# A selective scan in groups of four states: the next chunk's y begun one step later on TensorE, and one decay made one step earlier on ScalarE

## The chip, the core and the metric

The kernel runs on one core of a Trainium2 chip. The core has five engines that work side by side and wait for one another by semaphores: TensorE (PE) multiplies matrices into PSUM, VectorE (DVE) and ScalarE (ACT) read and write both memories, GpSimd (POOL) works on SBUF, SyncE (SP) starts transfers. Each engine takes its instructions in the order in which they are written. The metric is the time of the whole program on the device in microseconds; less is better.

## What is computed

The reference is a small vision tower for 16 images of 36 patches and a class token (592 tokens of 192 features): patch embedding and layer norm, a mixer that runs a selective scan forwards and backwards, and a mixture of eight experts. The change lies in the scan:

```python
def step(h, inp):
    dt_t, B_t, C_t, u_t = inp
    dA = jnp.exp(dt_t[:, :, None] * A)
    h = dA * h + (dt_t * u_t)[:, :, None] * B_t[:, None, :]
    y = (h * C_t[:, None, :]).sum(-1)
    return (h, y)
_, ys = jax.lax.scan(step, h0, (tm(dt), tm(Bm), tm(Cm), tm(u)))
y = jnp.transpose(ys, (1, 0, 2)) + u * Dp
```

Each channel carries 16 states. A state decays by `dA`, is driven by `dt * u * B`, and its product with `C` is added into `y`, which begins as `u * D`.

## The kernel before

The 2 x 192 channels of the two directions are three chunks of 128 partitions; the 592 tokens lie along the free dimension. For one chunk and one state, one VectorE instruction runs the recurrence over all tokens (a decay of zero at each image's first token parts the images). With 16 states and three chunks there are 48 such scans. They are done in twelve groups g of four states j = 0 to 3; four groups make a chunk, so that the chunk changes in groups 4 and 8. The order of the work is written out by hand for each engine; all loops are unrolled.

For each state the rows of B and C must stand on all 128 partitions. PE broadcasts them with a selector matrix (`bcast`, L1003): B of state 0 and 2 into PSUM banks 2 and 3, B of state 1 into 4 and 5, and B of state 3 and all four rows of C, one after another, into banks 6 and 7, from where ScalarE copies them to SBUF before PE may write the next (`copy_C` L539, `copy_B` L545). I call these broadcasts B0 to B3 and C0 to C3, and the copies by the same names. In each group:

- ScalarE makes the four decays (`decay`, L529: an exponential of the step size times a constant, into `dA0` to `dA2`, and into banks 4 and 5 for state 3) and the five copies.
- VectorE multiplies B0, B1 and B2 in place by `dt * u` (`drive`, L769) and runs the four scans (`scan`, L775), in the order drive 0, drive 1, scan 0, scan 1, drive 2, scan 2, scan 3.
- GpSimd multiplies the four states by the copied C (`weigh_by_C`, L398), and B3 by `dt * u` (`weigh_by_B`, L405). Behind groups 5 and 9 it also multiplies the finished y of a chunk by its gate (L427, L430, L431).
- PE adds the four products to y in PSUM banks 0 and 1, by a multiplication with the identity (`add_to_y`, L1024): those of states 1, 2 and 3 in the next group, that of state 0 in its own. At the start of a chunk it begins y with `u * D` (`begin_y`, L1031), which overwrites the banks, so that ScalarE must have copied the finished y of the chunk before to SBUF (`copy_y`, L551). That copy waits for all four additions of the last group of its chunk.

In a group that changes the chunk, PE's order is: B1, C0, the addition of product 1 of the group before, B3, of product 2, B2, C1, of product 3, then `begin_y`, the addition of product 0, C2, the next group's B0, and C3. On ScalarE a group runs: decay 0, decay 1, copy C0, decay 2, copy B3, copy C1, decay 3, the copy of y where there is one, copy C2, copy C3.

In group 0 and 1, behind the fourth scan, VectorE also makes the step sizes of the second and third chunk and their products with u (`step_size`, L751).

Of the kernel before, what the change touches and what calls it, by code (L numbers as in the profile page):

```python
# [46 lines left out]
QUADS = NS // 4  # L47
GROUPS = CC * QUADS
# [25 lines left out]
def vit_mamba_moe(nc, a):  # L74
    with ExitStack() as ctx:
# [390 lines left out]
        def _(act):  # L466
# [62 lines left out]
            def decay(g, j):  # L529
                c, n = divmod(4 * g + j, NS)  # L530
                if g > 0:
                    act.wait_ge(s_scan[j], g)
                src, dst = img(dt[:, c, :], 1, SEQ), dA[j][:] if j < 3 else across(MAIN[1])
                if j == 3:
                    act.wait_ge(s_scan[1], g + 1)
                    nc.scalar.activation(img(dst, 0, 1), zcol[:].rearrange("p (i o) -> p i o", o=1), ACT.Copy)
                nc.scalar.activation(img(dst, 1, SEQ), src, ACT.Exp, scale=negA[:, 4 * g + j:4 * g + j + 1]).then_inc(s_dA[j], 1)  # L537

            def copy_C(g, j):  # L539
                act.wait_ge(s_C[j], g + 1)  # L540
                if g > 0:
                    act.wait_ge(s_hc[j], g)
                nc.scalar.activation(Cs[j][:], across(COPIED), ACT.Copy).then_inc(s_Cs[j], 1)  # L543
# [7 lines left out]
            def copy_y(c):  # L551
# [4 lines left out]
                    act.wait_ge(s_gate, c)  # L556
                nc.scalar.activation(split(ysb), halves(0), ACT.Copy, scale=0.5).then_inc(s_ysb, 1)

            for g in range(GROUPS):
                if g % QUADS == 0:  # L560
                    act.wait_ge(s_dt, g // QUADS + 1)
                decay(g, 0)
                decay(g, 1)
                copy_C(g, 0)
                decay(g, 2)
                if g == 0:
                    log1p_exp(1)
                    log1p_exp(2)
                    act.wait_ge(s_lg, CC)
                copy_B(g)  # L570
                copy_C(g, 1)
                decay(g, 3)
                if g % QUADS == 0 and g > 0:
                    copy_y(g // QUADS - 1)
                copy_C(g, 2)
                copy_C(g, 3)
            act.preload_act_table_set("exp_and_others")

# [336 lines left out]
        def _(pe):  # L915
# [99 lines left out]
            def copied_C(g, j):  # L1015
                if j == 1:
                    pe.wait_ge(s_Bs, g + 1)
                elif j > 1:
                    pe.wait_ge(s_Cs[j - 1], g + 1)
                elif g > 0:  # L1020
                    pe.wait_ge(s_Cs[3], g)
                bcast(COPIED, cparts, 4 * g + j, s_C[j])
# [23 lines left out]
            for g in range(GROUPS):  # L1046
                if g > 0:
                    pe.wait_ge(s_scan[3], g)
                main_B(g, 1)
                copied_C(g, 0)  # L1050
                if g > 0:
                    add_to_y(g - 1, 1)
                copied_B(g)
                if g > 0:
                    add_to_y(g - 1, 2)
                pe.wait_ge(s_scan[0], g + 1)
                main_B(g, 2)
                copied_C(g, 1)
                if g > 0:
                    add_to_y(g - 1, 3)  # L1060
                if g % QUADS == 0:
                    if g > 0:
                        pe.wait_ge(s_ysb, g // QUADS)
                    begin_y(g // QUADS)
                add_to_y(g, 0)
                copied_C(g, 2)
                if g < GROUPS - 1:
                    pe.wait_ge(s_scan[2], g + 1)
                    main_B(g + 1, 0)
                copied_C(g, 3)  # L1070
            add_to_y(GROUPS - 1, 1)
            pe.wait_ge(s_oc, 1)
            pe.wait_ge(s_gate, 3)
# [213 lines left out]
```

## Time and profile before

| | before |
|---|---|
| median of 3 runs | 268.32 us (268.3 to 268.52) |
| profiled execution | 268.83 us |
| span in its profile | 267.0 us |
| mean granted clock of TensorE | 0.963 |
| busy: PE, DVE, ACT, POOL | 84%, 61%, 45%, 51% |
| the scan's eleven intervals from copy to copy of C2 | 96.70 us, from 66.58 to 163.28 |

The span is the time from the first to the last instruction of the profiled execution; that execution's own time is 1.83 us more. Busy shares are means over stages that differ much: the front of the program is the embedding and the projections, the scan fills roughly the span from 56 to 165 us, the experts follow. In the rows, a line number is that of the kernel, `out<-in` names the tensors, and the brackets give how long the engine was idle ahead of the instruction and what it waited for. Copies of C show as `Cs<-ps` on L543, decays as `dA<-mix,negA` or `ps<-mix,negA` on L537, broadcasts on L1005 (`cparts` for C, `bparts` for B), additions on L1027, the beginning of y on L1033, the copy of y as `xc<-ps` on L557, and the copy of B3 as `th<-ps` on L549. A row of a timeline that ends in x2 or x4 merges neighbours of one kind.

### The profile page before, as it was taken

What the parts mean: (1) busy time and instruction counts of PE and PEld (TensorE: products, weight loads), DVE (VectorE), ACT (ScalarE), POOL (GpSimd) and SP (SyncE); (2) the same over time, 40 slices, a digit from 0 to 9 for tenths busy, and PEclk for the clock granted to TensorE, in tenths of its full rate; (3) what the DMA queues carried; (4) which work ended last, traced back from release to release, by engine and by line L of the source; (5) the groups of instructions that cost most, each with busy time, mean ns of one, the idle gap of its engine ahead of it and who ended that gap; (6) DMA issues with size and microseconds to landing.
All of it is one profiled execution on the core that took longest, in us unless ns stands there. A gap on an engine that the chain in (4) does not pass through costs nothing.

```text
span 267.0 us, 3627 instructions
## 1 busy us (share of the span) xinstructions
PE 223.7 (84%) x1256; PEld 150.2 (56%) x1277; DVE 162.8 (61%) x264; ACT 120.6 (45%) x215; POOL 135.2 (51%) x113
## 2 busy tenths in 40 slices
PE   8998898667777877888768788997899999799970
PEld 4954455324434444545435345765467999699960
DVE  0097598977899986899869875174734323033320
ACT  0100389744775685667756766302123422122220
POOL 3022007514888895999858999112000154444453
PEclk9999999675999999999999999999999999999995
DMA  7999200000000000000000000002000266746522
GB/s 243 348 224 372 71 1 0 0 0 1 2 0 0 0 1 0 2 0 1 0 1 2 0 0 0 2 0 68 1 2 8 112 192 183 214 127 206 140 23 28
DMA packets 9338, 17.22 MB, mean 64 GB/s; under 512 B 2377, under 2 KB 6057, under 8 KB 9225
## 3 DMA queue, kind: packets, MB, share of 16 engines
q1 hardware_dynamic: 5433, 14.44, 16.3%
q0 software_dynamic: 2304, 1.09, 3.4%
q10 hardware_dynamic: 1584, 1.48, 2.0%
q8 instruction: 9, 0.15, 0.2%
q14 instruction: 8, 0.07, 0.1%
HBM read 15.19 MB, written 1.81 MB: 64 GB/s over the span
## 4 chain that ended last, share of the span: by engine, by line
PE 62%; ACT 15%; DVE 9%; issue 6%; DMA 4%; POOL 2%; SPq 0%; ACTq 0%; DVEq 0%; POOLq 0%
PE ps L1027 13%; PE ps L1005 7%; PE ps L922 7%; PE ps L1184 7%; PE ps L1162 7%; ACT dA L537 6%; ACT Cs L543 5%; PE ps L1131 4%; PE ps L1169 4%; PE ps L930 4%; DMA w<-W_dram 3%; DVE xc L729 3%; PE ps L1033 2%; DMA out_dram<-ye,destu 1%; PE ps L939 1%
## 5 line engine op out<-in xcount | busy, mean ns | idle before, releaser
L782 DVE TENSOR_TENSOR_SCAN xT<-dA,ps 128x592 f32<-128x592 f32 x36 | 48.6, 1377 | 3.1 <-issue 1.3
L543 ACT ACTIVATE Cs<-ps 128x592 f32<-128x592 f32 x48 | 31.7, 660 | 39.1 <-PE ps L1005 39.1
L403 POOL TENSOR_TENSOR xT<-xT,Cs 128x592 f32<-128x592 f32 x24 | 35.1, 1483 | 12.5 <-issue 9.6
L403 POOL TENSOR_TENSOR hc<-xT,Cs 128x592 f32<-128x592 f32 x24 | 34.4, 1435 | 12.6 <-DVE xT L782 12.5
L457 POOL DMA_INDIRECT out_dram<-ye,destu x16 | 25.5, 1594 | 24.0 <-DMA out_dram<-ye,destu 13.0
L773 DVE TENSOR_TENSOR ps<-mix,ps 128x592 f32<-128x592 f32 x36 | 27.0, 770 | 9.7 <-PE ps L1005 9.5
L922 PE MATMUL ps<-idle 128*128 128x512 bf16 x103 | 30.7, 423 | 2.4 <-DVE idle L648 1.2
L1005 PE MATMUL ps<-cparts,sel 96*128 96x512 bf16 x96 | 20.4, 294 | 12.7 <-ACT Cs L543 10.3
L1027 PE MATMUL ps<-hc,ident 128*128 128x296 f32 x96 | 29.8, 435 | 1.0 <-POOL hc L403 1.0
L906 DVE SCALAR_TENSOR_TENSOR Cs<-dA,ps 128x352 f32<-128x352 f32 x16 | 8.3, 518 | 36.0 <-ACT dA L611 36.0
L1027 PE MATMUL ps<-xT,ident 128*128 128x296 f32 x96 | 29.6, 431 | 0.0
L1005 PE MATMUL ps<-bparts,sel 96*128 96x512 bf16 x96 | 20.4, 294 | 9.8 <-ACT Cs L543 4.9
L537 ACT ACTIVATE dA<-mix,negA 128x576 f32<-128x576 f32 x36 | 26.4, 766 | 1.1 <-DVE mix L754 1.1
L1184 PE MATMUL ps<-w,act 128*88 128x192 f32 x128 | 22.4, 330 | 0.0
L922 PEld LDWEIGHTS ps<-idle 128*128 128x128 bf16 x124 | 12.8, 106 | 16.9 <-issue 6.4
L1162 PE MATMUL ps<-mix,w 128*128 128x176 f32 x128 | 20.8, 315 | 1.7 <-DMA w<-W_dram 1.7
L1027 PEld LDWEIGHTS ps<-hc,ident 128*128 128x128 f32 x96 | 17.7, 196 | 7.6 <-POOL hc L403 1.7
L1162 PEld LDWEIGHTS ps<-mix,w 128*128 128x128 f32 x128 | 19.4, 190 | 2.6 <-DMA w<-W_dram 2.0
L1184 PEld LDWEIGHTS ps<-w,act 128*88 128x88 f32 x128 | 19.5, 157 | 1.8 <-issue 1.2
L1005 PEld LDWEIGHTS ps<-cparts,sel 96*128 96x128 bf16 x96 | 6.7, 98 | 24.3 <-ACT Cs L543 17.4
L1027 PEld LDWEIGHTS ps<-xT,ident 128*128 128x128 f32 x96 | 16.4, 190 | 6.0 <-issue 0.4
L1005 PEld LDWEIGHTS ps<-bparts,sel 96*128 96x128 bf16 x96 | 6.6, 97 | 22.4 <-ACT Cs L543 10.4
(176 smaller groups left out, 336.6 us busy)
## 6 DMA issues: line engine op xcount, KB each, us to landing
w<-W_dram SPq DMA_DIRECT2D x8, 768.0 KB, 5.1
w<-W_dram SPq DMA_DIRECT2D x8, 384.0 KB, 3.2
xT<-xT_dram SPq DMA_DIRECT2D x6, 320.0 KB, 4.9
sel<-sel_dram SPq DMA_DIRECT2D x1, 1152.0 KB, 15.7
tokW<-tokW_dram ACTq DMA_DIRECT2D x6, 96.0 KB, 5.7
base<-base_dram SPq DMA_DIRECT2D x1, 480.0 KB, 8.3
w<-w_dram ACTq DMA_DIRECT2D x1, 438.0 KB, 12.4
out_dram<-h SPq DMA_DIRECT2D x4, 96.0 KB
```

The costliest lines, as they stand in the source:

```text
L403: nc.gpsimd.tensor_tensor(hc[j], hs[j], Cs[j][:], ALU.mult).then_inc(s_hc[j], 1)
L457: pool.indirect_dma_start(out=a["out"], out_offset=bass.IndirectOffsetOnAxis(ap=destu[:, k * E + e:k * E + e + 1], axis=0), in_=ye[e % 2][ ...
L537: nc.scalar.activation(img(dst, 1, SEQ), src, ACT.Exp, scale=negA[:, 4 * g + j:4 * g + j + 1]).then_inc(s_dA[j], 1)
L543: nc.scalar.activation(Cs[j][:], across(COPIED), ACT.Copy).then_inc(s_Cs[j], 1)
L773: V.tensor_tensor(main, du[:, g // QUADS, :], main, ALU.mult).then_inc(s_dbu[j], 1)
L782: V.tensor_tensor_scan(hs[j], decayed, driven, 0.0, ALU.mult, ALU.add).then_inc(s_scan[j], 1)
L922: mm(ps[:, bank, :], idle[:, 0:P], idle[:], start=True, stop=True)
L930: last = mm(ps[:, t, 0:D], xT[:, k, t * P:(t + 1) * P], tokW[:, k, :], start=k == 0, stop=k == PK - 1)
L1005: last = mm(ps[:, bank + lo // 512, 0:hi - lo], sel[:, n, :], parts[:, lo:hi], start=True, stop=True)
L1027: last = mm(ps[:, h, 0:HALF], ident[:], hc[j][:, h * HALF:(h + 1) * HALF], start=False, stop=False, skip_group_check=True)
L1162: mm(out(q, half), w1s[i][:, half * H + q * P:half * H + (q + 1) * P], mine(xgM), start=half == 0, stop=False, skip_group_check=True)
L1184: last = mm(ps[0:CAP, 4 + 2 * k + i, 0:D], act_t[i][:, q, k * CAP:(k + 1) * CAP], w2s[i][:, q, :], start=q == 0, stop=q == HC - 1)
```

## The change

On TensorE, in groups 4 and 8, `begin_y` and the addition of product 0 leave their place behind the addition of product 3. `begin_y` now comes at the end of the group, behind C3, and the addition of product 0 comes in the next group, behind its C0. On ScalarE, in every group, decay 0 of the next group comes ahead of the copy of C3 instead of behind it, and the copy of y comes behind the copy of C2 instead of ahead of it. The number of instructions stays.

```diff
@@ scalar engine
+            act.wait_ge(s_dt, 1)
+            decay(0, 0)
             for g in range(GROUPS):
-                if g % QUADS == 0:
-                    act.wait_ge(s_dt, g // QUADS + 1)
-                decay(g, 0)
                 decay(g, 1)
                 copy_C(g, 0)
                 decay(g, 2)
...
                 copy_B(g)
                 copy_C(g, 1)
                 decay(g, 3)
+                copy_C(g, 2)
                 if g % QUADS == 0 and g > 0:
                     copy_y(g // QUADS - 1)
-                copy_C(g, 2)
+                if g < GROUPS - 1:
+                    if (g + 1) % QUADS == 0:
+                        act.wait_ge(s_dt, (g + 1) // QUADS + 1)
+                    decay(g + 1, 0)
                 copy_C(g, 3)
@@ tensor engine
                 main_B(g, 1)
                 copied_C(g, 0)
+                if g > 1 and g % QUADS == 1:
+                    add_to_y(g - 1, 0)
                 if g > 0:
                     add_to_y(g - 1, 1)
                 copied_B(g)
...
                 if g > 0:
                     add_to_y(g - 1, 3)
-                if g % QUADS == 0:
-                    if g > 0:
-                        pe.wait_ge(s_ysb, g // QUADS)
-                    begin_y(g // QUADS)
-                add_to_y(g, 0)
+                fresh = g % QUADS == 0
+                if g == 0:
+                    begin_y(0)
+                if g == 0 or not fresh:
+                    add_to_y(g, 0)
                 copied_C(g, 2)
                 if g < GROUPS - 1:
                     pe.wait_ge(s_scan[2], g + 1)
                     main_B(g + 1, 0)
                 copied_C(g, 3)
+                if fresh and g > 0:
+                    pe.wait_ge(s_ysb, g // QUADS)
+                    begin_y(g // QUADS)
```

TensorE in group 4 before, from the addition of product 3 on (a broadcast is two rows of 512 and 80 columns; `mix` is `u * D`, `xT` the product of state 3, `hc0` that of state 0):

```order
L1027 MATMUL ps<-xT,ident 128x296 [waits hC_ready3]
L1027 MATMUL ps<-xT,ident 128x296
L1033 MATMUL ps<-mix,ident 128x296 [waits y_copied]
L1033 MATMUL ps<-mix,ident 128x296
L1027 MATMUL ps<-hc0,ident 128x296 [waits hC_ready0]
L1027 MATMUL ps<-hc0,ident 128x296
L1005 MATMUL ps<-cparts,sel 128x512 [waits C_copied1]
L1005 MATMUL ps<-cparts,sel 128x80
L1005 MATMUL ps<-bparts,sel 128x512 [waits scan_done2]
L1005 MATMUL ps<-bparts,sel 128x80
L1005 MATMUL ps<-cparts,sel 128x512 [waits C_copied2]
L1005 MATMUL ps<-cparts,sel 128x80
```

The same place in the changed kernel, whose lines are numbered three higher:

```order
L1030 MATMUL ps<-xT,ident 128x296 [waits hC_ready3]
L1030 MATMUL ps<-xT,ident 128x296
L1008 MATMUL ps<-cparts,sel 128x512 [waits C_copied1]
L1008 MATMUL ps<-cparts,sel 128x80
L1008 MATMUL ps<-bparts,sel 128x512 [waits scan_done2]
L1008 MATMUL ps<-bparts,sel 128x80
L1008 MATMUL ps<-cparts,sel 128x512 [waits C_copied2]
L1008 MATMUL ps<-cparts,sel 128x80
L1036 MATMUL ps<-mix,ident 128x296 [waits y_copied]
L1036 MATMUL ps<-mix,ident 128x296
L1008 MATMUL ps<-bparts,sel 128x512 [waits scan_done3]
L1008 MATMUL ps<-bparts,sel 128x80
```

C2, B0 and C3 now stand ahead of the row that waits for the copied y, and B1 stands right behind the new y; the addition of `hc0` has left the piece.

ScalarE in group 4 before, from decay 3 on (`xc` is the copied y, `Cs2` and `Cs3` the copied C, `dA0` and `dA1` decays of the next group):

```order
L537 ACTIVATE ps<-mix,negA 128x16x36
L557 ACTIVATE xc<-ps 128x592 [waits hC_summed2,hC_summed3,hC_summed1,hC_summed0]
L543 ACTIVATE Cs2<-ps 128x592 [waits hC_ready2,C_in_psum2]
L543 ACTIVATE Cs3<-ps 128x592 [waits hC_ready3,C_in_psum3]
L537 ACTIVATE dA0<-mix,negA 128x16x36 [waits scan_done0]
L537 ACTIVATE dA1<-mix,negA 128x16x36 [waits scan_done1]
L543 ACTIVATE Cs0<-ps 128x592 [waits hC_ready0,C_in_psum0]
```

The same place in the changed kernel:

```order
L537 ACTIVATE ps<-mix,negA 128x16x36
L543 ACTIVATE Cs2<-ps 128x592 [waits hC_ready2,C_in_psum2]
L557 ACTIVATE xc<-ps 128x592 [waits hC_summed2,hC_summed3,hC_summed1,hC_summed0]
L537 ACTIVATE dA0<-mix,negA 128x16x36 [waits scan_done0]
L543 ACTIVATE Cs3<-ps 128x592 [waits hC_ready3,C_in_psum3]
L537 ACTIVATE dA1<-mix,negA 128x16x36 [waits scan_done1]
L543 ACTIVATE Cs0<-ps 128x592 [waits hC_ready0,C_in_psum0]
```

The copy of C2 has passed the copy of y, and decay 0 has passed the copy of C3; in the other groups the piece reads the same without the copy of y.

## Rows read from the trace of the kernel before

**Rows 1.** Copies of C2: interval, length, busy PE PEld DVE ACT POOL (count), clock, DMA, GB/s
```profile
74.72:84.00 9.28, 6.91 (x32) 3.62 (x30) 9.21 (x9) 5.87 (x10) 7.19 (x6) 1.00 0.00 0
...
92.14:102.55 10.41, 8.02 (x37) 4.60 (x36) 8.37 (x8) 6.41 (x11) 7.50 (x7) 1.00 0.00 1
...
118.83:126.97 8.14, 6.93 (x33) 3.91 (x32) 7.68 (x8) 5.82 (x10) 7.96 (x6) 1.00 0.00 1
126.97:137.57 10.60, 8.02 (x37) 4.60 (x36) 8.37 (x8) 6.49 (x11) 7.22 (x6) 1.00 0.00 1
...
145.71:155.15 9.44, 7.02 (x33) 3.84 (x32) 7.28 (x8) 5.83 (x11) 8.80 (x8) 1.00 0.00 0
```

**Rows 2.** Timeline, ScalarE, plain interval: start, length, line, operation, [idle before]
```profile
118.83 0.66 ACT L543 ACTIVATE Cs<-ps 128x592 f32<-128x592 f32 x1 [0.92 <-PE ps L1005]
120.02 0.66 ACT L543 ACTIVATE Cs<-ps 128x592 f32<-128x592 f32 x1 [0.52 <-PE ps L1005]
120.58 1.43 ACT L537 ACTIVATE dA<-mix,negA 128x576 f32<-128x576 f32 x2
121.91 0.65 ACT L543 ACTIVATE Cs<-ps 128x592 f32<-128x592 f32 x1
...
125.32 0.74 ACT L537 ACTIVATE ps<-mix,negA 128x576 f32<-128x576 f32 x1
```

**Rows 3.** Timeline, TensorE, the same interval
```profile
119.55 0.42 PE L1005 MATMUL ps<-cparts,sel 96*128 96x512 bf16 x2 [0.50 <-ACT Cs L543]
...
120.73 0.42 PE L1005 MATMUL ps<-cparts,sel 96*128 96x512 bf16 x2 [0.29 <-ACT Cs L543]
121.00 1.24 PE L1027 MATMUL ps<-hc,ident 128*128 128x296 f32 x4
122.61 0.43 PE L1005 MATMUL ps<-bparts,sel 96*128 96x512 bf16 x2 [0.38 <-ACT Cs L543]
...
124.45 1.24 PE L1027 MATMUL ps<-xT,ident 128*128 128x296 f32 x4
125.52 1.16 PE L1027 MATMUL ps<-hc,ident 128*128 128x296 f32 x4
126.52 0.42 PE L1005 MATMUL ps<-cparts,sel 96*128 96x512 bf16 x2
```

**Rows 4.** Timeline, VectorE, one group
```profile
129.57 2.66 DVE L782 TENSOR_TENSOR_SCAN xT<-dA,ps 128x592 f32<-128x592 f32 x2 [0.34 <-issue]
132.54 0.78 DVE L773 TENSOR_TENSOR ps<-mix,ps 128x592 f32<-128x592 f32 x1 [0.31 <-PE ps L1005]
```

**Rows 5.** Timeline, the first change of chunk, ScalarE and TensorE
```profile
99.29 0.65 ACT L557 ACTIVATE xc<-ps 128x592 f32<-128x592 f32 x1
...
100.00 1.26 PE L1033 MATMUL ps<-mix,ident 128*128 128x296 f32 x4 [1.00 <-ACT xc L557]
101.10 1.16 PE L1027 MATMUL ps<-hc,ident 128*128 128x296 f32 x4
...
102.55 0.66 ACT L543 ACTIVATE Cs<-ps 128x592 f32<-128x592 f32 x1 [2.60 <-PE ps L1005]
```

**Rows 6.** Timeline, GpSimd and TensorE, groups 6 and 10
```profile
115.67 1.44 POOL L403 TENSOR_TENSOR hc<-xT,Cs 128x592 f32<-128x592 f32 x1
...
117.38 1.16 PE L1027 MATMUL ps<-hc,ident 128*128 128x296 f32 x4
...
152.11 1.42 POOL L403 TENSOR_TENSOR hc<-xT,Cs 128x592 f32<-128x592 f32 x1
...
153.59 1.26 PE L1027 MATMUL ps<-hc,ident 128*128 128x296 f32 x4 [1.03 <-POOL hc L403]
```

**Rows 7.** Timeline, GpSimd and VectorE, end of group 1
```profile
75.52 2.07 POOL L403 TENSOR_TENSOR xT<-xT,Cs 128x592 f32<-128x592 f32 x1 [0.65 <-issue]
...
75.55 0.75 DVE L754 TENSOR_TENSOR mix<-mix,xc 128x592 f32<-128x592 f32 x1
76.33 1.89 DVE L756 TENSOR_TENSOR mix<-mix 128x592 f32<-128x592 f32 x1
```

## The prediction, made before the changed kernel was run

> **What bounds the kernel now.** I read the clock and span first, then the chain that ended last, then that chain by stretches, then the engines' timelines inside one stretch. The change touches only the scan, a loop over twelve groups g of four states j. Because the chain comes back once per group to ScalarE's copy of C2 (the copy of the broadcast row of C for j = 2), I cut the loop into eleven intervals, each from the start of that copy in one group to its start in the next; together they are 96.70 us of the 267.0 us span. Rows 1 show the kinds: seven "plain" intervals of 8.13 or 8.14 us (one stands there), the two that contain a change of channel chunk, 10.41 and 10.60, one of 9.28 (group 1 to 2) and one of 9.44 (group 9 to 10). The granted clock is 1.00 in all of them [rows 1], so the scan's time is a matter of order, not of clock.
>
> In a plain interval no engine is full; three engines hand work round. Take T = 118.83, the start of the copy of C2 [rows 2]. TensorE (PE) broadcasts C3 when that copy is done (119.55, T+0.72); ScalarE sits idle 0.52 for it and copies C3 at 120.02 (T+1.19); then come decay 0 and decay 1 of the next group from 120.58, and at 121.91 the copy of the next C0 [rows 2]. PE can broadcast that C0 at 120.73, adds product 1 to y at 121.00, and then waits 0.38 for the copy of C0 before it broadcasts B3 at 122.61, T+3.78 [rows 3]. From B3 on PE is gapless up to the next C2, so from B3 to the next copy of C2 there are 126.97 - 122.61 = 4.36 us. VectorE (DVE) is idle twice in such a group: 0.34 ahead of the first scan, which waits for decay 0, and 0.31 ahead of the third drive, which waits for B2 [rows 4].
>
> At a change of chunk PE stops for the copy of the finished y: ScalarE copies it at 99.29, PE has been idle 1.00 when it begins the new y at 100.00, adds product 0 at 101.10, and only then broadcasts C2, so that ScalarE stood idle 2.60 before its copy of C2 at 102.55 [rows 5].
>
> **The decay ahead of the last copy.** Nothing is added or removed: one exponential per group changes places with the copy of C3. Its steps, from the same T: a copy gives way to the next instruction after 0.56 (120.02 to 120.58), a decay after 0.66 (half of 120.58 to 121.91) [rows 2]. So decay 0 starts at T+0.56, the copy of C3 at T+1.22 instead of T+1.19: the decay fits into the 0.52 in which ScalarE waited for PE. The copy ends at T+1.88, PE broadcasts C0 0.06 later (T+1.94) and begins the addition at T+2.21. Decay 1 starts at T+1.78, the copy of C0 at T+2.45 and ends at T+3.10. An addition holds PE for 1.07 when another follows (124.45 to 125.52) and the last one for 1.00 (125.52 to 126.52) [rows 3], so B3 can go at T+3.28, where its copy has been ready since T+3.15. B3 comes 0.50 earlier, the 4.36 behind it stay, and the plain interval is 7.64. What has to keep up: DVE loses its wait of 0.34 too, since decay 0 is now done before the drives are; its floor is 8.14 - 0.34 - 0.31 = 7.49 [rows 4], so 0.15 of the wait for B2 stays. The moved decay also waits for the scan that last read its buffer; in the group of rows 4 that scan is over by 130.9 (129.57 and half of 2.66), while the decay would come behind a copy of C2 that starts near 135 (126.97 + 8.14). The wait for the step size is passed one group sooner, for chunks whose step sizes are ready in groups 0 and 1 [rows 7], while the decays are wanted in groups 3 and 7.
>
> Not every plain interval gets the 0.50. In group 5 to 6 GpSimd puts in one gate product: product 0 of group 6 starts at 115.67 and ends at 117.11, its addition stood at 117.38 [rows 6], so this interval can gain 0.27 less a 0.05 hand-over, 0.22. From group 9 to 10 two gate products already make PE wait 1.03 for product 0 [rows 6]: no gain. From group 1 to 2 DVE has no wait of its own to lose (9.21 of 9.28 busy [rows 1]): no gain. Two of the seven plain ones follow a chunk change and are counted below. That leaves four full ones (0 to 1, 2 to 3, 6 to 7, 10 to 11): 4 x 0.50 = 2.00, and 0.22.
>
> **The new y behind the broadcasts.** In the group of the change PE now goes from the addition of product 3 straight to C2. A whole addition drops out of the interval, so the copy of C2 comes at 7.64 - 1.00 = T+6.64; ScalarE's decay 3, which ended its turn at T+7.15 (125.32 + 0.66 [rows 2]), is 0.50 earlier and lets it start at 6.65. In place of 10.41 the interval is 6.64. The work comes back in the next one. With T' the start of this copy of C2: ScalarE copies y at T'+0.56, decays at 1.12, copies C3 at 1.78 until 2.44. PE has C3 out at 0.72, waits for the copy of y until 1.27 (0.56 + 0.66 and a hand-over of 0.05, as from 120.68 to 120.73 above), begins y (1.10, 100.00 to 101.10 [rows 5]) until 2.37, broadcasts B1 and C0 (0.27 each, as 120.73 to 121.00) until 2.91, where the copied C3 has been ready since 2.49, then adds product 0 and product 1 (1.07 each) and sends B3 at T'+5.05. With 4.36 behind it the interval is 9.41 in place of 8.14. Pair by pair: 10.41 + 8.14 = 18.55 becomes 16.05, a gain of 2.50; the second pair I give the same gain, leaving its extra 0.19 in. Covers: product 0's buffer is given back later, at T'+4.14, but GpSimd can't refill it before the first scan, which waits for a drive on B1 and so can't end before about T'+4.9; the two small memsets that wait for the addition in group 8 lie in the same slack.
>
> **Sum.** 2.00 + 0.22 + 2 x 2.50 = 7.22 us. What follows the last copy of C2 has no moved instruction and goes along rigidly. The profiled execution took 268.83, so it would take 261.6; the median of the runs is 268.32, 0.51 lower, which makes **261.1**. Bounds of the terms: the decay from 0.00 to 0.65 an interval (DVE's two waits), the chunk pair from 1.0 (only the stall of 1.00 gone) to 3.0 (also the 0.29 in which PE still waits for y, and some 0.1 a step). I take the worked values, since each step has a row of its own kind.
>
> **Rivals.**
> 1. *The decay pushes the copy of C3 back by its whole length, or DVE or GpSimd takes over as the bound.* Then C0 goes at T+2.56, B3 at T+3.90, and the plain interval gains nothing or loses 0.12. Only the pairs are left, with 2 x 2.3 at most: 263.7. Against it: the 0.52 idle ahead of that copy [rows 2]. For it: DVE has just 0.15 to spare.
> 2. *The stall for y only moves.* PE waits the old 1.00 instead of 0.29 in the new place, with B1 and C0 queued behind it: 0.71 more, twice, 262.5. Against it: the copy of y waits for an addition that is now done before C2 is even broadcast.
> 3. *A collision in group 1 falls out otherwise.* There, at 75.55, DVE does two products with both inputs in SBUF while GpSimd's products run; the second takes 1.89 against the first's 0.75, and GpSimd's takes 2.07 against 1.42 elsewhere [rows 6, 7]. The two began 0.03 apart. Both move by the same 0.50, so I leave it as it is; if the other engine comes first, DVE, which bounds that interval, waits up to 1.42 more (262.5) or is spared 1.14 (260.0). The Trainium skill says this of such pairs (SBUF — State Buffer, Who interferes with whom): a VectorE instruction with two SBUF inputs contends with a GpSimd one that reads SBUF, and the order of issue decides who blocks. The two rows agree with it.
> 4. *Slower: GpSimd's products stretch.* Place: the five products a group, in a schedule that sets them tighter against DVE's work. At the 2.07 of the contended row [rows 7] a group is 5 x 2.07 = 10.35 on GpSimd alone, against 8.14: in nine groups some 20 us slower, 288. It decides from 1.63 a product on (8.14 / 5). Against it: in plain groups the same products take 1.42 to 1.44 beside scans and drives [rows 6]; those read one input from PSUM. The Trainium skill says (SBUF — State Buffer, Who interferes with whom) that a VectorE instruction with at most one SBUF input, outside its two-port modes, does not contend with GpSimd; the rows fit.
>
> **Chances.** Forecast 0.70 (261.1, its own range 260.5 to 261.9); rival 1 0.10; rival 2 0.07; rival 3 0.07, either side; rival 4 0.03; a wash of small losses 0.03. For eight in ten I go out to 260.2 below (part of rival 3) and 263.0 above (rivals 2 and 3, and half of rival 1). Within 0.2% (0.5 us) is about what a measurement of this kernel can't tell from no change. Faster 0.95, same 0.02, slower 0.03.
>
> **What would show it.** Plain intervals of 7.6 with no idle ahead of the copy of C3 and none ahead of B3; DVE without its wait ahead of the first scan and with some 0.15 ahead of the third drive; intervals of about 6.6 and 9.4 at both chunk changes, PE waiting about 0.3 for the copy of y; 9.28 and 9.44 unchanged. Wrong it would be with plain intervals still near 8.1, or with B1 late and DVE idle by over 1 us in the group behind a chunk change.

## The result: 264.13 us, 1.5% faster, but above the predicted range

The changed kernel took 264.13 us (median of four executions, 263.37 to 264.94) against 268.31 us for the kernel before (four, 267.97 to 268.52), a ratio of 0.9846 with an interval of 0.9815 to 0.9877. Forecast were 261.1 us and a range of 260.2 to 263.0. The direction is right; the time is 3.0 us above the forecast and outside its range. Here and below, medians are of all executions, and ratios leave out those more than 1.5% above the fastest of the same kernel (in this first series none of either kernel is). The profiled execution of the changed kernel took 264.01 us, its span is 262.2 us.

I cut the span at the first and the last copy of C2: what lies ahead of the scan, its eleven intervals, what lies behind. Three windows of one execution each, first of the kernel before, then of the changed kernel; the columns are the stretch, its length, the busy time of PE, PEld, DVE, ACT and POOL, the granted clock, the DMA share and GB/s:

```profile
0.00:66.58 66.58, 55.80 (x229) 33.15 (x244) 42.67 (x85) 27.33 (x42) 18.82 (x25) 0.90 0.41 126
66.58:163.28 96.70, 77.78 (x360) 44.10 (x358) 84.39 (x80) 65.36 (x112) 82.95 (x61) 1.00 0.00 1
163.28:267.00 103.72, 90.11 (x668) 72.97 (x675) 35.76 (x101) 27.91 (x61) 33.40 (x28) 0.97 0.30 84
```

```profile
0.00:67.24 67.24, 57.50 (x243) 33.78 (x244) 42.77 (x85) 27.33 (x43) 18.82 (x25) 0.90 0.41 125
67.24:156.32 89.08, 76.03 (x360) 45.04 (x358) 82.84 (x79) 64.95 (x113) 82.42 (x61) 1.00 0.00 1
156.32:262.20 105.88, 92.12 (x675) 74.39 (x675) 35.73 (x101) 27.92 (x61) 33.77 (x28) 0.96 0.31 82
```

The scan fell from 96.70 to 89.08: 7.62 us, where 7.22 were forecast. But 0.66 was lost ahead of it and 2.16 behind it, in stretches that the change does not touch; 7.62 - 2.82 = 4.80 is what the spans differ by.

**Inside the scan.** The intervals that answer to [rows 1], in windows of the changed kernel:

```profile
74.86:84.13 9.27, 6.74 (x32) 3.70 (x30) 9.20 (x9) 5.84 (x10) 7.24 (x6) 1.00 0.00 0
91.76:98.39 6.63, 5.91 (x28) 3.18 (x28) 6.60 (x7) 5.72 (x11) 6.43 (x6) 1.00 0.00 1
98.39:107.68 9.29, 8.62 (x41) 5.66 (x42) 8.45 (x9) 6.47 (x12) 8.59 (x7) 1.00 0.01 2
115.71:123.33 7.62, 6.75 (x33) 4.00 (x32) 7.59 (x8) 5.79 (x10) 7.62 (x6) 1.00 0.00 1
123.33:129.97 6.64, 5.55 (x28) 3.11 (x26) 6.38 (x7) 5.72 (x11) 6.43 (x6) 1.00 0.00 1
139.26:148.69 9.43, 6.84 (x33) 3.92 (x32) 7.17 (x8) 5.79 (x10) 8.63 (x7) 1.00 0.00 0
```

Plain intervals are 7.62 or 7.63 (forecast 7.64), the two that hold a change of chunk 6.63 and 6.64 (6.64 and, with the extra 0.19 kept, 6.83), the ones behind them 9.29 (9.41); 9.27 and 9.43 stayed. In the plain interval shown (group 6 to 7), DVE is now busy for 7.59 of 7.62 and GpSimd for all of it: the slack that the change used is gone there.

The timeline of ScalarE from a copy of C2 on, which answers to [rows 2]:

```profile
91.76 0.66 ACT L543 ACTIVATE Cs<-ps 128x592 f32<-128x592 f32 x1 [0.92 <-PE ps L1008]
92.32 0.77 ACT L537 ACTIVATE dA<-mix,negA 128x576 f32<-128x576 f32 x1
92.98 0.65 ACT L543 ACTIVATE Cs<-ps 128x592 f32<-128x592 f32 x1
...
94.19 0.66 ACT L543 ACTIVATE Cs<-ps 128x592 f32<-128x592 f32 x1
```

The copy of C3 starts 1.22 behind that of C2, as forecast, with no idle ahead of it; the copy of C0 at 2.43 (2.45). The timeline of TensorE, for the same group up to B3 and then behind the first change of chunk, answers to [rows 3, 5]:

```profile
93.69 0.42 PE L1008 MATMUL ps<-cparts,sel 96*128 96x512 bf16 x2 [0.25 <-ACT Cs L543]
93.95 1.24 PE L1030 MATMUL ps<-hc,ident 128*128 128x296 f32 x4
95.03 0.42 PE L1008 MATMUL ps<-bparts,sel 96*128 96x512 bf16 x2
...
99.06 0.42 PE L1008 MATMUL ps<-bparts,sel 96*128 96x512 bf16 x2 [0.72 <-DVE xT L785]
99.33 0.42 PE L1008 MATMUL ps<-cparts,sel 96*128 96x512 bf16 x2
99.65 1.26 PE L1036 MATMUL ps<-mix,ident 128*128 128x296 f32 x4
...
101.26 2.23 PE L1030 MATMUL ps<-hc,ident 128*128 128x296 f32 x8
103.33 0.42 PE L1008 MATMUL ps<-bparts,sel 96*128 96x512 bf16 x2
```

B3 goes out 3.27 behind the copy of C2 (forecast 3.28), straight behind the addition. After the change of chunk, y is begun at 99.65, which is T'+1.26 (T'+1.27). What was not foreseen stands one row earlier: the next B0 waits 0.72 for a scan, so that C3 goes out at T'+0.94 and not T'+0.72. It is hidden: the copy of y ends at T'+1.21, and PE begins y 0.05 later with no idle time of its own, so that the forecast wait of 0.3 for y does not show. The two additions from 101.26 to 103.33 take 2.07, not 2.14, and with the steps ahead of them they put B3 at T'+4.94 in place of 5.05: this is the 0.12 by which 9.29 is below 9.41.

VectorE's timeline, two groups, which answers to [rows 4]:

```profile
109.85 2.65 DVE L785 TENSOR_TENSOR_SCAN xT<-dA,ps 128x592 f32<-128x592 f32 x2
112.73 0.78 DVE L776 TENSOR_TENSOR ps<-mix,ps 128x592 f32<-128x592 f32 x1 [0.23 <-PE ps L1008]
...
118.20 2.66 DVE L785 TENSOR_TENSOR_SCAN xT<-dA,ps 128x592 f32<-128x592 f32 x2
120.77 0.77 DVE L776 TENSOR_TENSOR ps<-mix,ps 128x592 f32<-128x592 f32 x1
```

The wait of 0.34 ahead of the first scan is gone in both. Ahead of the third drive 0.23 is left in one group and nothing in the other (0.15 forecast).

**Behind the scan.** TensorE's timeline at the fifth expert's products, and the granted clock by the microsecond (stretch, length, busy PE, clock, DMA share, GB/s), in the changed kernel:

```profile
222.76 3.96 PE L1170 MATMUL ps<-mix,w 128*128 128x176 f32 x16 [1.92 <-DMA w<-W_dram]
226.65 1.79 PE L1177 MATMUL ps<-mix,w 64*128 64x176 f32 x16
```

```profile
222.00:223.00 1.00, 0.24 (x1) 1.00 0.66 115
223.00:224.00 1.00, 1.00 (x8) 0.97 1.11 384
224.00:225.00 1.00, 1.00 (x5) 0.50 0.95 393
...
226.00:227.00 1.00, 1.00 (x5) 0.50 0.78 109
227.00:228.00 1.00, 1.00 (x14) 0.82 0.05 6
```

PE waits 1.92 us for the fifth expert's first weights. Soon after it starts again its clock falls to 0.50, the 1.2 GHz level, for some 3.4 us. In the execution of the kernel before the same place reads otherwise:

```profile
229.47 2.65 PE L1162 MATMUL ps<-mix,w 128*128 128x176 f32 x16 [1.66 <-DMA w<-W_dram]
232.05 1.46 PE L1169 MATMUL ps<-mix,w 64*128 64x176 f32 x16
```

The wait is 0.26 longer and the products (3.96 + 1.79) - (2.65 + 1.46) = 1.64 slower, 1.90 of the 2.16 lost behind the scan. Ahead of the scan PE is at 0.50 in both kernels, in two stretches of several us between 49 and 67 us that begin in waits of 2.27 and 2.40 in before and 2.28 and 2.40 in the changed kernel; where the clock falls and returns differs from execution to execution. Of the 0.66 lost there, 0.11 is lost before the first of these waits ends (the broadcast behind it starts at 50.96 in before and at 51.07 in the changed kernel). Another 0.36 lies in twelve products of zeros that both kernels run right behind that broadcast, ahead of the next one: 4.95 us in before, 5.31 in the changed kernel, and 4.44 in the first repeat below, where the clock fell later.

### The profile page after: what moved, and what is told of

It is laid out like the page before. It is cut to its first block and busy times, and to the rows that moved or that the text cites. A ratio compares the mean times of both kernels' runs of the same rounds, so it can differ in the third digit from the quotient of the medians.

```text
span 262.2 us, 3648 instructions
## 1 busy us (share of the span) xinstructions
PE 225.7 (86%) x1277; PEld 153.2 (58%) x1277; DVE 161.3 (62%) x264; ACT 120.2 (46%) x215; POOL 135.0 (51%) x113
## 5 line engine op out<-in xcount | busy, mean ns | idle before, releaser
L925 PE MATMUL ps<-idle 128*128 128x512 bf16 x124 | 32.8, 419 | 1.2 <-DVE idle L651 1.2
L537 ACT ACTIVATE dA<-mix,negA 128x576 f32<-128x576 f32 x36 | 27.7, 773 | 1.1 <-DVE mix L757 1.1
L1170 PE MATMUL ps<-mix,w 128*128 128x176 f32 x128 | 22.1, 328 | 1.9 <-DMA w<-W_dram 1.9
L1170 PEld LDWEIGHTS ps<-mix,w 128*128 128x128 f32 x128 | 20.5, 199 | 2.9 <-DMA w<-W_dram 2.2
L785 DVE TENSOR_TENSOR_SCAN xT<-ps,dBu 128x592 f32<-128x592 f32 x12 | 16.4, 1370 | 4.4 <-POOL dBu L410 2.6
```

What stands on the lines that cost most here:

```text
L785: V.tensor_tensor_scan(hs[j], decayed, driven, 0.0, ALU.mult, ALU.add).then_inc(s_scan[j], 1)
L925: mm(ps[:, bank, :], idle[:, 0:P], idle[:], start=True, stop=True)
L1170: mm(out(q, half), w1s[i][:, half * H + q * P:half * H + (q + 1) * P], mine(xgM), start=half == 0, stop=False, skip_group_check=True)
```

## Experiments

Theory: the scan gains about what was forecast in every execution; outside it, an idle TensorE loses its clock at places that differ by execution, in both kernels, and the first four executions of the changed kernel were unlucky. Rival: the change itself brings the loss, so that 264 us is its level. "Ratio" is to the runs of the kernel before on the same chip in the same series. Front (ahead of the scan), scan and tail (behind it) are of the profiled execution, the tail to within 0.05 us. The first series is the one of the result; the three repeats come from later series.

**1. The changed kernel again, unaltered, in three later series.** For the first repeat:

> The changed kernel once more, unaltered. Theory A (the scan gained what was forecast, 7.6 us in the profiled run; the missing part went behind the scan, where TensorE's granted clock fell to the 1.2 GHz level for 3.4 us behind the wait for the fifth expert's weights): about 264, the scan's eleven intervals again 89 us, and the time from the last copy of C2 to the end 105 to 106 wherever the clock falls there and about 104 where it doesn't. Theory B (the profiled run's scan was a lucky one): the eleven intervals come out near 92.

For the second repeat:

> The changed kernel unaltered, once more. Theory (the four executions first measured, 263.4 to 264.9, were of a spread that the clock makes, with the scan the same in all): scan 89.1 us, a median between 261 and 264.5, and the executions differ by how long the clock stood at 0.50. Rival (the first median is the kernel's own and the 261.3 us were of one chip): 264 with a spread below 1 us.

For the third repeat:

> The changed kernel unaltered, on the chip of the run before, so that the order of loads and the change are measured against one set of runs. Theory: scan 89.1 us in the profile, ratio 0.972 to 0.976 as in two earlier series, and executions near 264 to 265 only where the granted clock is 0.96 or lower. Rival (the first series, 0.9846 [0.9815, 0.9877], is the kernel's own level): 0.982 or more.

| run | median us (range) | ratio [interval] | front | scan | tail | wait for weights |
|---|---|---|---|---|---|---|
| first repeat | 261.30 (260.42 to 263.97) | 0.9736 [0.9686, 0.9786] | 66.12 | 89.11 | 103.67 | 1.57 |
| second repeat | 262.35 (261.27 to 265.71) | 0.9751 [0.9692, 0.9810] | 68.16 | 89.10 | 103.64 | 1.20 |
| third repeat | 262.53 (260.86 to 263.06) | 0.9747 [0.9699, 0.9794] | 67.65 | 89.12 | 104.03 | 1.72 |

The scan is 89.1 in each. Three series on three chips agree on a ratio near 0.9745, which on 268.31 us is 261.5 us; the first series was not met again. In none of these three profiles does the clock fall behind the wait for weights; third repeat, timeline of TensorE:

```profile
223.01 2.65 PE L1170 MATMUL ps<-mix,w 128*128 128x176 f32 x16 [1.72 <-DMA w<-W_dram]
225.60 1.46 PE L1177 MATMUL ps<-mix,w 64*128 64x176 f32 x16
```

Three of the four executions of the first series had a mean granted clock of 0.959 or 0.960. Of the 18 executions of the three later series one had 0.960 or less (0.958, 265.71 us), and of 93 executions of the kernel before, in five series, 19 had, with a median of 272.2 against 269.1 for the rest. So such executions were not more frequent with the change, 4 of 22 against 19 of 93, and the first series held three of the four. Why they came together there isn't known; that it is a property of that chip is not excluded. Only one of the three has a profile; where the clock fell in the other two is not known either.

**2. Each half of the change alone.** First the decay moved, PE's order as before (edits against the changed kernel):

```diff
                 decay(g, 3)
-                copy_C(g, 2)
                 if g % QUADS == 0 and g > 0:
                     copy_y(g // QUADS - 1)
+                copy_C(g, 2)
...
-                fresh = g % QUADS == 0
...
+                if g % QUADS == 0:
+                    if g > 0:
+                        pe.wait_ge(s_ysb, g // QUADS)
+                    begin_y(g // QUADS)
+                add_to_y(g, 0)
...
```

> The kernel before with the decay alone moved ahead of the last copy of C; the new y and its copy stay in their old places. By the prediction's chain every interval of the scan that is bound by it loses 0.50, the two with the stall for y too: 7.6 in six plain ones, 8.0 from group 5 to 6, 9.28 and 9.44 unchanged, 9.9 and 10.1 at the changes of chunk, sum 92.4 for 96.70, 4.3 us less. By the rival (the decay pushes the copy of C3 back, or VectorE or GpSimd takes over) the plain intervals stay at 8.0 to 8.3 and the sum at 96 to 98.

Then the new y behind the broadcasts, decay 0 back at the head of the group:

```diff
-            act.wait_ge(s_dt, 1)
-            decay(0, 0)
             for g in range(GROUPS):
+                if g % QUADS == 0:
+                    act.wait_ge(s_dt, g // QUADS + 1)
+                decay(g, 0)
...
-                if g < GROUPS - 1:
-                    if (g + 1) % QUADS == 0:
-                        act.wait_ge(s_dt, (g + 1) // QUADS + 1)
-                    decay(g + 1, 0)
                 copy_C(g, 3)
```

> The kernel before with the new y alone begun behind the broadcasts; the decay stays behind the last copy of C. By the prediction's chain plain intervals stay 8.14, the change of chunk takes 8.14 - 1.00 = 7.14 and the interval behind it 9.4, a pair of 16.55 for 18.55, 2.0 us less each and 4.1 in all. By the rival (the stall for y only moves) the interval behind it takes 10.1 and the whole gain is 2.7.

| interval | before | decay alone | y alone | both |
|---|---|---|---|---|
| plain | 8.14 | 7.62 | 8.14 | 7.62 |
| group 5 to 6 | 8.14 | 8.04 | 8.14 | 8.03 |
| first change of chunk, and the one behind it | 10.41, 8.14 | 9.89, 7.62 | 7.15, 9.30 | 6.63, 9.29 |
| second change, and the one behind it | 10.60, 8.14 | 10.08, 7.62 | 7.15, 9.30 | 6.64, 9.29 |
| scan | 96.70 | 92.47 | 92.31 | 89.08 |

Both came as expected: 4.23 and 4.39 us of scan. Together they are worth 7.62 and not 8.62. The missing 1.00 is 0.5 at each change: the interval behind it is 9.29 or 9.30 with the decay moved and without, since there PE's chain through the new y sets the end. The second change shows that the 0.19 goes without any decay moved: 7.15 and 7.15. The times (264.92 us, ratio 0.9861 [0.9776, 0.9945]; 264.17 us, 0.9835 [0.9636, 1.0034]) fit but are loose.

The profile of the decay alone showed the fall of the clock behind the wait for weights again, with only half of the change; timeline of TensorE:

```profile
225.18 4.06 PE L1165 MATMUL ps<-mix,w 128*128 128x176 f32 x16 [1.99 <-DMA w<-W_dram]
229.17 1.69 PE L1172 MATMUL ps<-mix,w 64*128 64x176 f32 x16
```

In the profile of y alone PE did not wait for the fifth expert's weights at all, and the tail was 102.79. There the load landed 5.5 us after its issue; it took 7.3 in before and 7.6 in the changed kernel, where the first weights of the other experts loaded in the same loop took 4.3 to 5.1. So the wait hangs on this one transfer, which is long in most profiles and not in all; why it is long, no run shows.

**3. The wait for weights filled, in both kernels, or bought off with a third buffer.** The filling:

```diff
+                if e == 4:
+                    pe.wait_ge(s_yec[1], 2)
+                    for _ in range(7):
+                        mm(ps[:, 5, :], idle[:, 0:P], idle[:], start=True, stop=True)
                 pe.wait_ge(s_w1[i], 16 * (e // 2 + 1))
```

> The changed kernel with seven 512-column multiplications of zeros put on TensorE ahead of the wait for the fifth expert's weights, some 1.5 us, less than the wait of 1.9. Theory A: the granted clock stays 1.00 behind that wait, the products that took 3.96 and 1.79 take 2.65 and 1.46 again, and the time falls by 1.6 us against the changed kernel, to about 262.5. Theory B: nothing changes, about 264.1.

> The kernel before with the same seven multiplications. Its clock did not fall behind the wait (1.7 us there), so theory A expects no change, 268.3 within 0.3; if the kernel before also loses its clock there in most executions, it gains up to 1.6, to 266.7, and then the drop is no part of the difference between the two kernels.

The third buffer (with it the loads go out an expert sooner, and buffers and semaphores are chosen by `e % 3`; these lines are left out):

```diff
-        w1s = [sb(f"w1_{i}", [P, W1C]) for i in range(2)]
+        w1s = [sb(f"w1_{i}", [P, W1C]) for i in range(3)]
```

> The changed kernel with three buffers in place of two for the experts' first weights, so that the third expert's load goes out at the start and each later one an expert sooner. Theory A: the wait of 1.9 us for the fifth expert's weights goes and the clock does not fall, so the time falls by 1.9 + 1.6 = 3.5 us, to about 260.6. If the transfers as a whole are the bound there, the wait comes back at a later expert and the gain is under 2. Theory B has nothing to say on it beyond the 1.9 of the wait.

Filled, the changed kernel took 261.58 us (ratio 0.9710 [0.9670, 0.9750]), the kernel before 269.82 (1.0018 [0.9991, 1.0045]); with the third buffer 261.25 (0.9723 [0.9674, 0.9771]), its tail 102.02. Neither changed kernel differs from the unaltered 0.9736 of the same series by more than the intervals, and the kernel before does not differ from 1. In that series none of the six executions of the unaltered changed kernel had a clock of 0.960 or less, so there was hardly a fall to cure. The buffer took 1.65 us off the tail in its profile, and a front longer by 1.76 hid it. These runs settle nothing about the fall.

**4. The wait stretched, in the kernel before.** The first attempt held the load until the third expert's products were scaled (`sp.wait_ge(s_act[1], e - 1)`):

> The kernel before, with the load of the fifth expert's first weights held until the third expert's products are scaled: TensorE's wait for them, 1.7 us in the profile of before, becomes some 2.8 us. Theory (a TensorE that waits about 1.9 us or longer at this place loses its clock, in either kernel, and the products behind the wait run at the 1.2 GHz level): the first row of products behind the wait takes 3.9 to 4.1 us in place of 2.65 and the next 1.7 in place of 1.46, so the kernel loses 1.1 us of wait and 1.6 us of clock, 2.7 us against before. Rival (the fall of the clock was an accident of single executions, or belongs to the changed kernel): 2.65 and 1.46 stay, and only 1.1 us is lost.

> The same late load, and ten 512-column products of zeros that TensorE runs inside the wait. Theory: the clock stays at 1.00, the products behind the wait take 2.65 and 1.46 us, and the kernel loses only the 1.1 us of wait against before. Rival (the length of the wait alone costs): no different from the kernel with the late load and no products of zeros.

It stretched nothing, since the load already went out later than that: wait 1.77, products 2.65 and 1.46, 269.09 us (1.0004 [0.9963, 1.0046]); with zeros 270.27 (1.0063 [1.0028, 1.0098]). Inconclusive. The second:

```diff
                 sp.wait_ge(s_hp[1], e - 1)
+                if e == 4:
+                    sp.wait_ge(s_hp[0], e)
```

> The kernel before, with the load of the fifth expert's first weights held until the first half of the fourth expert's products is done, some 2.1 us later than it goes out in before: TensorE's wait for them, 1.7 us there, becomes some 3.8 us. Theory (a long wait at this place takes the clock, in either kernel): the row of products behind the wait takes about 4.0 us in place of 2.65 and the next 1.7 in place of 1.46; against before 2.1 us of wait and 1.6 us of clock are lost, some 3.7 us, in nearly every execution. Rival (falls of the clock behind the scan are not made by the wait): 2.65 and 1.46 stay in the profile, and 2.1 us are lost.

> The same held load, with eighteen 512-column products of zeros (some 3.8 us) in the wait. Theory: the clock stays at 1.00 behind the wait, the rows take 2.65 and 1.46 us, and 2.1 us are lost against before. Rival (the length of the wait alone costs): as much is lost as without the zeros.

The load went out some 2.4 us later but let the products begin 5.2 us after its issue in place of 7.4, so that the wait grew only to 1.91, not to 3.8, and by the median no time was lost (269.51 us, 0.9994 [0.9960, 1.0028]). In the profiled execution (272.05 us), though, the clock fell behind it; timeline of TensorE without and then with the zeros:

```profile
230.89 4.33 PE L1164 MATMUL ps<-mix,w 128*128 128x176 f32 x16 [1.91 <-DMA w<-W_dram]
235.15 1.46 PE L1171 MATMUL ps<-mix,w 64*128 64x176 f32 x16
```

```profile
228.41 3.83 PE L1154 MATMUL ps<-idle 128*128 128x512 bf16 x17
232.08 2.55 PE L1168 MATMUL ps<-mix,w 128*128 128x176 f32 x16
234.56 1.46 PE L1175 MATMUL ps<-mix,w 64*128 64x176 f32 x16
```

Here the kernel before, with its load held but without any of the change, takes 4.33 for what is 2.65 elsewhere. With the zeros the products are at 2.55 and 1.46, but eighteen zeros outlast the wait and cost more than they save: 271.87 us (1.0088 [1.0049, 1.0128]). The "nearly every execution" of the expectation did not come true: 2 of 12 executions had a mean clock of 0.960 or less. That such a fall can occur without the change is shown, by this one profile.

**5. Zeros ahead of the scan and in it, the last time with the third buffer.** `keep_warm(8, b)` runs eight products of zeros, 512 columns each, into PSUM bank b.

```diff
+            pe.wait_ge(s_hi, 2)
+            pe.wait_ge(s_r1, 2)
+            keep_warm(8, 7)
             pe.wait_ge(s_sel, 16)
...
                 main_B(g, 2)
+                if g == 0:
+                    keep_warm(8, 0)
```

> The changed kernel with two stretches of multiplications of zeros more on TensorE ahead of the scan's first broadcasts and inside group 0, where it sits idle for 2.3 and 2.4 us and where in every profile so far the granted clock fell to the 1.2 GHz level, sooner in one execution and later in another. If the clock there is what spreads the executions of one kernel, the first copy of C2 comes at 62 to 63 us in place of 66.1 to 68.0, the scan stays 89.1, and the time is 4 us less with a smaller spread, some 257. If the spread comes from the transfers at the start, the first copy stays spread and the time gains 2 at most.

> The kernel before with the same two stretches. The two kernels with them differ by the change alone, as the changed kernel and the kernel before do. Theory A (the change is worth what the scan shows, in every execution): 7.6 us more than the changed kernel with the stretches, some 265, scan 96.7. Rival (the shift in time itself costs the changed kernel its clock behind the scan): the difference is 4 to 6 us, and the part behind the scan is longer in the changed kernel by the rest.

> The changed kernel with a third buffer for the first weights, the products of zeros ahead of the scan and in group 0 as in the run before, and eight more in group 2, where TensorE waited 3.1 us and then ran three us at 0.50. Theory (idle TensorE loses its clock, each stretch by itself): the front stays near 63.8 us, the second interval falls from 12.58 to about 11.2, the part behind the scan from 103.6 to about 102.2; sum 261.1 - 1.4 - 1.4 = 258.3 us of span, 260.1 us of time, against 261.3 of the changed kernel alone. Rival (whatever is won ahead is given back by the collisions of VectorE and GpSimd in the first groups): 261 or more.

The fronts came: 63.84 with the change, 61.96 without. But the scan gave it back: 93.71 in place of 89.1, and 100.78 in place of 96.70, all in the first two intervals; 262.93 us (0.9786 [0.9695, 0.9877]) and 268.71 (0.9989 [0.9943, 1.0035]). The two kernels with zeros differ by 5.8 us and not by the expected 7.6: their scans differ by 7.07 and their tails are equal (103.55), but in the front of the changed one the clock fell at 57.9 us, and there the eight zeros of group 0 took 3.38 in place of 1.89. Windows of those two intervals, then VectorE's and GpSimd's timelines in the first of them, in the changed kernel with zeros:

```profile
63.84:72.79 8.95, 6.75 (x32) 3.72 (x30) 8.88 (x9) 5.83 (x10) 6.71 (x5) 1.00 0.01 2
72.79:85.37 12.58, 8.74 (x33) 4.89 (x34) 12.38 (x11) 5.84 (x11) 8.73 (x6) 0.86 0.00 0
```

```profile
65.11 1.90 DVE L759 TENSOR_TENSOR mix<-mix 128x592 f32<-128x592 f32 x1
...
64.65 3.66 POOL L403 TENSOR_TENSOR xT<-xT,Cs 128x592 f32<-128x592 f32 x2 [0.89 <-ACT Cs L543]
```

With a faster front GpSimd's pair of products runs into VectorE's product in group 0 as well (1.90; in the first repeat it took 0.78 there), then into both of its products in group 1, where PE waits 3.10 and its clock falls. The Trainium skill (SBUF — State Buffer, Who interferes with whom) says that the order of issue decides which of two such engines waits. The first of the two products in group 1 took 0.75 in the first repeat, where GpSimd's pair began 0.03 ahead of it, and 1.76 with the zeros, where the pair began 0.30 ahead; this fits as far as 0.03 us can be read in the rows. More zeros in group 2 brought the second interval to 10.93 (11.2 expected) and the span to 257.7, but the tail stayed at 103.5 (102.2 expected), since the clock fell at 174.6 us, and the median is 261.46 (0.9737 [0.9664, 0.9810]): no better than the unaltered kernel.

**6. The wait taken away by the order of loads.** SyncE's queue sends an expert's second weights ahead of the next expert's first weights, and stands waiting for their buffer: in before the fifth expert's first weights go out at 222.12, 1.0 us after PE began the fourth's products. With the order turned round they go out 2.6 us ahead of those products (213.78 and 216.34 in the changed kernel):

```diff
-            for e in range(2, E):
-                sp.wait_ge(s_hp[1], e - 1)
-                sp.dma_start(w1s[e % 2][:], a["W1"][e]).then_inc(s_w1[e % 2], 16)
-                sp.wait_ge(s_yec[e % 2], TOP * (e // 2))
-                sp.dma_start(w2s[e % 2][:], a["W2"][e]).then_inc(s_w2[e % 2], 16)
+            for e in range(2, E + 1):
+                if e < E:
+                    sp.wait_ge(s_hp[1], e - 1)
+                    sp.dma_start(w1s[e % 2][:], a["W1"][e]).then_inc(s_w1[e % 2], 16)
+                if e > 2:
+                    sp.wait_ge(s_yec[(e - 1) % 2], TOP * ((e - 1) // 2))
+                    sp.dma_start(w2s[(e - 1) % 2][:], a["W2"][e - 1]).then_inc(s_w2[(e - 1) % 2], 16)
```

> The changed kernel, with SyncE's order of loads altered: an expert's first weights go out ahead of the second weights of the expert before, so that those of the fifth go out some 3.7 us earlier than at present. Theory: the wait of 1.2 to 1.9 us for the fifth expert's weights goes, and with it the fall of the clock that follows it in some executions; the part behind the scan is 102.0 to 102.4 us in the profile, the scan 89.1, and the ratio to before is 0.967 to 0.970 in place of 0.974 to 0.975. Rival (the loads then share the DMA engines and another wait takes its place): the ratio stays at 0.974.

> The same order of loads, and products of zeros ahead of the scan and in groups 0 and 2, as in the run with three buffers and zeros. Theory: front 62 to 64 us, scan 92.1, behind it 102.0 to 102.4; span 256.5 to 258 us, a ratio of 0.963 to 0.967. Rival (zeros ahead of the scan buy nothing, since the first two intervals of the scan give it back): the ratio of the kernel with the order of loads alone.

> The kernel before, with the altered order of SyncE's loads and nothing else. Theory (the wait for the fifth expert's weights, with the fall of the clock in some executions, lies behind the scan in both kernels alike): the wait goes, the part behind the scan is 102.0 to 102.4 us, the scan stays 96.7, the time falls by 1.2 to 2.0 us against before, ratio 0.993 to 0.9955. Rival (the wait costs only together with the change): 1.000. If the order gives far more than 2 us, executions with a fall of the clock behind the wait are common in before too.

| run | median us (range) | ratio [interval] | front | scan | tail |
|---|---|---|---|---|---|
| changed, new order | 259.49 (258.80 to 262.33) | 0.9607 [0.9560, 0.9655] | 68.03 | 89.07 | 103.40 |
| the same with zeros | 260.03 (258.57 to 260.53, and one of 462.24) | 0.9612 [0.9559, 0.9665] | 63.64 | 92.06 | 102.30 |
| before, new order | 267.20 (266.63 to 268.70) | 0.9936 [0.9903, 0.9969] | 66.77 | 96.71 | 101.92 |

TensorE's timeline in the changed kernel with the new order shows no wait ahead of the fifth expert's products:

```profile
220.21 2.83 PE L1194 MATMUL ps<-w,act 128*88 128x192 f32 x16
222.88 2.55 PE L1172 MATMUL ps<-mix,w 128*128 128x176 f32 x16
225.36 1.46 PE L1179 MATMUL ps<-mix,w 64*128 64x176 f32 x16
```

The kernel before gains 1.9 us by the order alone, and none of its twelve executions had a mean clock of 0.960 or less (lowest 0.965). This fits the theory that the wait, with the falls behind it, lies behind the scan in both kernels. With the change the order gives the best kernel of this study, 259.49 us. Its profile still lost 1.4 us of tail: the clock fell at 177 us, behind a wait of 1.37 for VectorE, where ten transposes took 2.68 (2.02 behind the same wait in the first repeat, without a fall). The zeros brought nothing beyond the order (0.9612 and 0.9607), as the rival of that run had it. The product of the two ratios, 0.9747 x 0.9936 = 0.9685, is above the 0.9607 measured; where the rest comes from isn't known, since the unaltered changed kernel did not run in that series.

## Why the prediction was wrong, step by step

- **Bound and clock of the scan:** right. The clock is 1.00 in every interval of the scan in all runs without zeros.
- **The decay, 0.50 a plain interval:** right, 0.50 to 0.52 in four intervals, 2.05 for 2.00. In group 5 to 6 it was 0.11 for 0.22: the addition of product 0 came 0.22 sooner, but begun behind a wait for GpSimd it held PE for 1.10 and not 1.00. The half alone gave the same within 0.01.
- **The chunk pairs, 2.50 each:** mis-sized, 2.63 and 2.81. Two additions take 2.07 and not 2.14, and the second pair's extra 0.19 went. The wait of 0.72 for a scan ahead of B0 was overlooked; it came in place of the wait for y and cost nothing.
- **Sum of the scan, 7.22:** it came to 7.62, a little too small.
- **Rivals 1 and 2:** did not occur; the copy of C3 starts at 1.22, y is begun at T'+1.26. **Rival 3:** the collision in group 1 stayed as it was; GpSimd's pair begins at 75.66, VectorE's contended product takes 1.88 as in [rows 7], and the interval is 9.27. That the rows agree with the order of issue is more than they show: in [rows 7] GpSimd's product begins 0.03 ahead and is the one that is stretched first. **Rival 4:** did not occur; product times kept their level (1.44).
- **"What follows the last copy of C2 has no moved instruction and goes along rigidly":** this step failed. It is true of the instructions, not of the time: the sum put the difference ahead of the scan and behind it at nothing. In the profiled execution the tail was 2.16 longer, 1.90 of it by a wait for weights of 1.92 in place of 1.66 and then the clock at 0.50, and the front 0.66 longer. Over the seven profiles with the changed scan and no zeros ahead of it the front alone went from 66.12 to 68.16.
- **The range:** it was made from the costs of the edits only. Executions of one kernel differ by 260.42 to 263.97 in one series without any edit, and the median of a few moves with them. The three later medians, 261.30, 262.35 and 262.53, lie in the range, but their own kernels of before were 269.1 to 269.5, about 1 us above the 268.3 that the forecast started from. So the first series paired slow executions of the changed kernel with quick ones of the kernel before, which is bad luck; that the range left no room for it is the error.
- **What stays open:** why three of the first four executions had the low clock. That the wait for weights makes PE lose its clock is suggested by profiles (falls behind 1.91, 1.92 and 1.99; none behind 1.20 to 1.77), not shown by a run in which the wait was set at will: the attempts to set it failed. Nor does the length of a wait alone decide, since with the new order the clock fell behind a wait of 1.37 at another place.

## What to carry to other kernels

A term worked out row by row inside one stretch can be good to 0.4 us in 7 while the time of the program is off by 3, because stretches that the change does not touch differ between executions: read the span in three parts, ahead, inside and behind, before you explain a difference, and give the range the spread that the untouched parts show in several executions. Where TensorE waits for a transfer, the wait can cost more than its length (1.64 us more in the first profile), so a queue that sends an early load behind a blocked one is worth turning round. And zeros that keep TensorE's clock up ahead of a tuned schedule change where two engines meet in it; here the scan gave back most or all of what they won.

## What the hardware showed that I had not expected

The clock did not fall at a fixed point of a wait. Behind the scan of the changed kernel it fell 1.2 us after PE had started again (222.76, and the window from 224 us on at 0.50). Ahead of the scan it fell inside the wait of 2.27 us in the kernel before, and behind that wait in the first repeat of the changed kernel; by the microsecond, first before, then the repeat:

```profile
49.00:50.00 1.00, 0.00 (x0) 0.51 0.00 0
50.00:51.00 1.00, 0.04 (x1) 0.50 0.00 0
```

```profile
50.00:51.00 1.00, 0.00 (x0) 1.00 0.00 0
51.00:52.00 1.00, 0.87 (x5) 1.00 0.00 0
52.00:53.00 1.00, 1.00 (x4) 0.52 0.00 0
```

In both, PE is idle at 50 us; in one it has lost its clock there, in the other it loses it two us later. The first copy of C2 then came at 66.58 and 66.12.
